# Rescaling pending sums group by group in front of the takes, in a chunked delta-rule decoder layer

### What does this kernel compute?

```python
def step(St, inp):
    kt, qt, vt, at, bt = inp
    Sk = jnp.einsum('bhij,bhj->bhi', St, kt)
    err = Sk - vt
    Sn = at[..., None] * St - (bt[..., None] * err)[..., None] * kt[:, :, None, :]
    ot = jnp.einsum('bhij,bhj->bhi', Sn, qt)
    return (Sn, ot)
S0 = jnp.zeros((Bb, H, DV, DQK), x.dtype)
_, outs = jax.lax.scan(step, S0, (tfirst(k), tfirst(q), tfirst(v), tfirst(a), beta.transpose(1, 0, 2)))
```

### What does the change do?

The rescaling leaves its place in front of the block's second half. For levels 8 and 16 it is still one instruction, now behind the masks of the next block and in front of the takes. For levels 32 and 64 each take is preceded by the rescaling of its own group of columns: 8 or 16 instructions of 128x256 instead of one of 128x2048 or 128x4096. The semaphore `rescaled` goes; VectorE waits on its own step count instead (`done`).

```diff
@@ -951,20 +951,25 @@  (take)
             if mid in RESCALED:
-                dve.wait_ge(q["rescaled"], upto("rescaled", r) + RESCALED[mid])
+                if not in_halves(m):
+                    rescale(mid, qi)
+                done()
                 dve.tensor_tensor(dst, dst, src, ALU.add).then_inc(signal, 1)
             else:
                 dve.tensor_copy(dst, src).then_inc(signal, 1)
 
-        def rescale(mid):
+        def rescale(mid, qi=None):
 
             m = lowbit(mid)
             par = mid - m
             if par:
                 wait("merged", last_step(par) + 1)
-            t = free(tot[m][:, par // m:par // m + 1, :], 0, [[0, 2], [0, m], [1, NB]])
-            reg = RP[:, :, mid:mid + m, :]
-            dve.tensor_tensor(reg, reg, t, ALU.mult).then_inc(q["rescaled"], 1)
+            row, g = tot[m][:, par // m:par // m + 1, :], groups(m)
+            if qi is None:
+                reg, t = RP[:, :, mid:mid + m, :], free(row, 0, [[0, 2], [0, m], [1, NB]])
+            else:
+                reg, t = RP[:, :, mid:mid + m, qi::g], free(row, qi, [[0, 2], [0, m], [g, NB // g]])
+            step(dve.tensor_tensor(reg, reg, t, ALU.mult))
 
@@ -987,8 +992,6 @@
             mid = 8 * (n + 1)
-            if mid in RESCALED:
-                rescale(mid)
             wait("v4_ready", n + 1)
             solve4(n, 1)
@@ -1013,6 +1016,8 @@
                 weigh_keys(n + 1)
                 mask_block(n + 1)
                 m = lowbit(mid)
+                if in_halves(m) and mid in RESCALED:
+                    rescale(mid)
                 for i in range(groups(m)):
                     take(STEP[(mid, m, 0)] + i, first=in_halves(m))
```

More of the change, by code:

```diff
@@ L200 @@
 BY_CHUNK = dict(
-    v_ready=(N8, N8 - 1), pold_ready=(N8 - 1, N8), rescaled=(len(rescaled_mids(0)), len(rescaled_mids(1))),
+    v_ready=(N8, N8 - 1), pold_ready=(N8 - 1, N8),
     kt_done=(QUADS, 0), vt_done=(QUADS, 0), kt_out=(QUADS, 0), vt_out=(QUADS, 0), st_done=(QUADS, 0),
@@ L933, in weigh_outputs @@
             dve.tensor_tensor(PR[:, 0:384], GQ[:, 0:384], Z[:, :], ALU.mult).then_inc(q["prod_ready"], 1)
-        RESCALED = {mid: i + 1 for i, mid in enumerate(rescaled_mids(ch))}
+        RESCALED = rescaled_mids(ch)
         def take(s, first=False):
```

### What does the profiler show before the change?

How to read it: one execution, slowest core, us unless ns; L and a number is a source line. 1 busy time by engine, 2 the same in 40 slices (tenths; PEclk the granted TensorE clock), 3 DMA queues, 4 the chain that set the end, 5 groups by cost and what they waited for, 6 DMA issues and landing times.

```text
span 2049.5 us, 19295 instructions
## 1 busy us (share of the span) xinstructions
PE 1508.6 (74%) x4898; PEld 907.1 (44%) x4902; DVE 1411.1 (69%) x2980; ACT 762.7 (37%) x1829; POOL 736.0 (36%) x1213
## 2 busy tenths in 40 slices
PE   6757877787778777787688777877787777627744
PEld 2235555653345555452455556533455554402222
DVE  5877677528577677458676775285776774589977
ACT  4623322246413323256233233464223223456533
POOL 0355355103155355103553551031553551016513
PEclk9879989899888989899798898998889898859977
DMA  3100000012000000021000000110000000200000
GB/s 124 39 13 1 1 1 0 1 41 62 20 1 1 1 1 0 1 72 40 12 1 1 0 1 1 41 62 21 0 1 0 1 1 0 77 0 0 0 0 21
DMA packets 11579, 34.06 MB, mean 17 GB/s; under 512 B 1864, under 2 KB 5328, under 8 KB 10448
## 3 DMA queue, kind: packets, MB, share of 16 engines
q1 hardware_dynamic: 11472, 32.84, 4.8%
HBM read 31.78 MB, written 1.05 MB: 16 GB/s over the span
## 4 chain that ended last, share of the span: by engine, by line
DVE 40%; PE 39%; issue 11%; ACT 7%; DMA 1%; POOL 1%; DVEq 0%; SPq 0%; POOLq 0%; ACTq 0%
PE psum L490 9%; DVE V L827 8%; PE psum L431 7%; DVE PD L904 4%; DVE W L908 3%; DVE m_h L1520 3%; PE psum L612 3%; PE psum L409 3%; PE psum L384 2%; PE psum L593 2%; DVE V L1008 2%; PE psum L456 2%; DVE psum L1515 2%; DVE RP L955 2%; DVE W L897 2%
## 5 line engine op out<-in xcount | busy, mean ns | idle before, releaser
L431 PE MATMUL psum<-KQ,K 128*128 128x256 f32 x640 | 295.2, 580 | 5.5 <-ACT scr L702 2.2
L827 DVE SCALAR_TENSOR_TENSOR V<-V,vec 128x512 f32<-128x512 f32 x288 | 241.4, 847 | 70.0 <-ACT V L675 62.9
L384 PE MATMUL psum<-xT,wall 128*128 128x512 f32 x512 | 248.0, 631 | 27.6 <-ACT A L662 17.2
L490 PE MATMUL psum<-scr,VT 128*128 128x128 f32 (+3 forms) x768 | 209.8, 388 | 78.5 <-issue 37.9
L955 DVE TENSOR_TENSOR RP<-RP,psum 128x128 f32<-128x128 f32 (+3 forms) x312 | 114.7, 404 | 140.5 <-PE psum L490 138.5
L431 PEld LDWEIGHTS psum<-KQ,K 128*128 128x128 f32 x640 | 164.2, 284 | 85.5 <-ACT scr L702 32.0
L490 PEld LDWEIGHTS psum<-scr,VT 128*128 128x128 f32 x768 | 131.8, 224 | 139.0 <-issue 91.9
L456 PE MATMUL psum<-cst,V 128*128 128x128 f32 x320 | 90.3, 314 | 112.7 <-DVE V L1008 58.8
L384 PEld LDWEIGHTS psum<-xT,wall 128*128 128x128 f32 x512 | 101.1, 202 | 159.4 <-issue 101.9
L713 ACT COPY VT<-psum 128x128 f32<-128x128 f32 x320 | 78.8, 270 | 242.2 <-PE psum L456 241.7
L1135 POOL TENSOR_TENSOR scr<-K,KQ 128x192 f32<-128x192 f32 (+2 forms) x192 | 118.8, 645 | 74.3 <-PE psum L409 38.2
(11 more groups left out here) (223 smaller groups left out, 3140.3 us busy)
## 6 DMA issues: line engine op xcount, KB each, us to landing
wall<-in_wall SPq DMA_DIRECT2D x32, 512.0 KB, 3.6
wall<-in_wg SPq DMA_DIRECT2D x4, 1024.0 KB, 4.8
wall<-in_wo SPq DMA_DIRECT2D x4, 1024.0 KB, 4.7
x<-in_x SPq DMA_DIRECT2D x1, 1024.0 KB, 6.0
V<-in_xT SPq DMA_DIRECT2D x1, 1024.0 KB, 7.8
f_w<-in_w1T SPq DMA_DIRECT2D x1, 1024.0 KB, 5.3
f_w<-in_w2T SPq DMA_DIRECT2D x1, 1024.0 KB, 7.4
f_w<-in_w3T SPq DMA_DIRECT2D x1, 1024.0 KB, 9.9
```

The lines of the kernel that those rows point to most:

```text
L384: mm = pe.matmul(PJ[j % 4][:, :], wall[:, hl % HALF, mat, kt, :], xc[:, kt, :], start=(kt == 0), stop=(kt == KT - 1))
L431: pe.matmul(out, kk, qq, start=True, stop=True).then_inc(q["gram_done"], 1)
L490: pe.matmul(out, VT[:, s % RV, :], rhs, start=True, stop=True, skip_group_check=True)\
L827: ins = dve.scalar_tensor_tensor(out=cv[i % 2], in0=raw[i % 2][:, B * k:B * k + CW], scalar=vec[:, g, hl, TAPS * mat + k:TAPS * mat + k + ...
```

### What were the times without the change?

| | before |
|---|---|
| time, median of 3 runs | 2046.53 us (2046.25 to 2051.34) |
| the profiled execution: own time | 2051.3 us |
| its span | 2049.5 us |
| busy: TensorE (PE) | 1508.6 us, 74% |
| busy: VectorE (DVE) | 1411.1 us, 69% |
| busy: ScalarE (ACT), GpSimd (POOL) | 762.7 us, 736.0 us |
| the chain that ended last: DVE, PE, issue, ACT | 40%, 39%, 11%, 7% |
| mean granted TensorE clock | 0.869 |

### What was predicted before the run?

A ring was taken to set each round's end: VectorE solves, TensorE turns and merges, VectorE takes. Terms of -5 (level 64), +6 (level 32), +6 (level 8) and -2 us (level 16) gave +5 us, 2051 us, range 2039 to 2062.

### Faster or slower?

The edit saved 0.7% of the run time.

| | before | after |
|---|---|---|
| time, median | 2051.3 us (2046.25 to 2055.45, 12 runs) | 2037.2 us (2023.66 to 2042.39, 12 runs) |
| the profiled execution: own time | 2051.3 us | 2040.91 us |
| its span | 2049.5 us | 2039.1 us |
| DVE busy, instructions | 1411.1 us, 2980 | 1417.8 us, 3052 |
| POOL busy | 736.0 us | 710.9 us |

The ratio is 0.993, with an interval of 0.9917 to 0.9943: 0.7% faster, where 2051 us was forecast, slightly slower than the three runs then known. VectorE is even busier than before, by 6.7 us: the gain lies in where its work stands.

The account below looks back on a forecast made before the run.

Parts of the forecast that it names:

- level 16: Fourteen sites: VectorE gets ahead, but TensorE's output products hold the next turn; an allowance of -2 us.
- strongest way to the other side: Rescaling by group costs 0.4 us, level 8's fits its gap: losses 4 us, level-64 and level-16 gains 13 us, total 2037 us.
- condition on level 8: Part of the way to 2037 us: the level-8 rescaling fits its gap in front of the takes.
- Level 8: Thirty sites: some 0.35 us lost at each of the sixteen following level 16, nothing at the others; +6 us.
- the 1.24: Level-8 rescaling takes up to 1.24 us when GpSimd works beside it, against a new gap of 0.88 us.
- Level 32: Six sites: removal frees almost nothing, the tail of takes costs 1.3 us, 0.3 us back at some sites; +6 us.
- taking the rescaling away frees little: Level 32: L889 waits 0.90 us for TensorE even behind the rescaling, so its removal frees almost nothing.
- the gaps between the merges: 0.8 us gaps, where TensorE puts a Gram product between merges, hold the rescaling by group, estimated at 0.55 us.
- Level 64: Two sites: some 3.6 us leave the path before L889, some 1.3 us come back in the takes; -5 us.

### Why was the prediction wrong?

The forecast was 2051 us, 5 us added to the 2046.53 us of the three runs then known; measured were 2037.2 us against 2051.3 for the kernel before over twelve runs, 0.7% faster. So the change was forecast at +5 us and came out at -14.

In what follows a site is a place between two blocks at which pending sums are rescaled, and its level is the number of tokens merged there. From the end of the output weighing (L933) to the next block's first instruction (L893) VectorE does the second half of its block (from L889), the products at the block's end (L914 to L1008, which make `V`) and the masks, and then takes TensorE's merges. TensorE does its output and query products in that time, and then turns `V` and merges.

**The main cause is level 16.** The forecast gave its fourteen sites 2 us in all, since TensorE's output and query products were said to hold the next turn whatever VectorE does. That step failed: it holds at five of the fourteen sites in the trace before, where these products took 4.9 us with the granted clock partly at 1.2 GHz. At nine of the fourteen sites they took 3.2 us at 2.4 GHz, and TensorE then idled, for 2.20 us at the site looked at, until VectorE had the block's values ready. At such sites the stretch from the output weighing to the next block fell from 9.2 us on average to 6.8; where TensorE was slow it stayed at 7.95 us. Over the fourteen sites the two traces differ by 20.5 us. Two runs show that it is this level: with level 16 put back in front of the second half and the rest of the change kept the kernel took 2051.66 us, no faster than before (ratio 1.0006, 0.9987 to 1.0024); with the level-16 rescaling moved and nothing else it took 2042.89 us against 2050.69 (0.9965, 0.995 to 0.9981). The size is less sure: the first of these runs says 14 us, the second 8. Which sites have TensorE at the higher clock differed from trace to trace, and that their number sets the size is argued, not shown. Why the clock differs between such sites stays open; ahead of the quick and of the slow one looked at, TensorE had idled for the same 1.44 us.

The forecast also named 2037 us, as its strongest way to the other side. That the time came out there is luck in part: this way wanted 0.4 us for a rescaling by group (it took 0.63), losses of 4 us in all (level 32 alone lost 13.4 in the traces) and gains of 13 us at levels 16 and 64 (23 in the traces). Its condition on level 8 held.

**The gain has more than one part, and the forecast knew none at its size.** The rescaling's own 1.2 us stood in front of VectorE's second half. It also pushed the products at the block's end into the time in which GpSimd multiplies the next queries, and there they took 0.73 and 0.67 us instead of 0.29 and 0.28. From L889 to the end of the masks it took 4.98 us instead of 3.95. The Trainium skill ("SBUF — State Buffer", section "Who interferes with whom") says that a VectorE instruction with two SBUF inputs contends with a GpSimd instruction that reads SBUF, and that the order of issue decides which of the two is blocked. Both inputs of these products lie in SBUF, and the trace agrees: the first of them, which began 0.15 us behind GpSimd's, took 0.73 us, and 0.29 where GpSimd began later. A third part is in TensorE: behind its 2.20 us of idle time the merges ran partly at 1.2 GHz (granted clock 0.68 at the site looked at, 1.00 after the change), which cost 0.47 us there and 3.4 us over the seven sites that show it. With GpSimd's products only held back until VectorE has finished, and the rescaling where it was, the kernel took 2037.45 us (0.9939, 0.9924 to 0.9955), as much as the change gained. That holds them back at every block, and of the 15.2 us that came off in its trace 10.0 are level 16's. With the level-16 rescaling moved as well it took 2028.1 us (0.9895, 0.9864 to 0.9926), so the instruction's own time seems to count besides, though the two intervals just touch. No run sets the part of the clock apart from the other two.

**Level 8 costs nothing.** The forecast charged 0.35 us at sixteen sites, since the rescaling had taken up to 1.24 us and the gap in front of the first takes is 0.88 us. In the new place it took 0.77 us at the site looked at and 0.74 on average (0.93 before), and the stretch from the masks to the next block stayed at 1.40 us at fourteen of the sixteen sites; at the other two the rescaling took 1.10 us and the stretch 0.24 us more. All thirty sites together changed by 0.2 us. The step that failed is the 1.24: a duration beside GpSimd's work in the old place, carried over to the new one. In the new place GpSimd works beside it too, from 606.42 to 608.99 at the site looked at, and yet it costs 0.77 us, against 0.68 where GpSimd is idle; why it costs less there is not shown.

**Level 32 was under-sized.** Its loss was put at 6 us for six sites; the traces show 13.4. That taking the rescaling away frees little was right: the second half still waited for TensorE, 2.56 us instead of 0.90 at one site. The cost of the takes was put at 1.3 us a site and measured 2.2. Two things were wrong. One rescaling by group took 0.63 us, not 0.55, so eight of them cost 5.0 us in place of one of 2.28. And the gaps between the merges did not hold it: in the program the rescaling stands behind the wait for the merge, so the first one began only when the merge was done. With it issued ahead of that wait the kernel took 2029.4 us (0.991, 0.9882 to 0.9938), but only 0.4 us a site came off at level 64 and 2.4 us in all at level 32; the rest is VectorE itself, which needs 1.3 us a group in the last groups while the merges are ready. The whole shows less of this: with the level-32 rescaling put back whole the kernel took 2032.66 us (0.9923, 0.9904 to 0.9942; the change 0.993, 0.9917 to 0.9943), so what level 32 costs in the end is not settled.

**Level 64 was right in kind.** By the forecast 3.6 us were to leave the path in front of the second half at each of two sites and 1.3 to come back in the takes, 5 us together. The traces show 3.3 less and 2.0 more, 2.8 us together.

### What carries over to other kernels?

Before a wait is called bound by one engine, look at several of its sites: here TensorE's own work in it took 3.2 us at some and 4.9 at others, and only the quick ones had anything to gain. An instruction moved on one engine also moves what follows it against the other engines: count what the next instructions will then run beside, since several short ones that each meet GpSimd's work cost more (1.03 us here) than the one long one that met it after the change (1.36 us, and 1.21 where GpSimd was idle). Count the other engine's loss too: beside that long one GpSimd's three next products took 2.27 us, and 1.55 at the same site before. And splitting one instruction into eight so that it fits gaps is paid for first in its own time (5.0 us for 2.28), and behind the wait it did not use the gaps; issued ahead of it, only 0.4 us a site came off at level 64.

### What did the runs show of the hardware?

- A quicker TensorE made the loop from VectorE through TensorE and back slower before the change: level-16 sites took 9.2 us where its products ran in 3.2 us and 7.95 where they took 4.9. GpSimd's products, which start behind them, then met VectorE's, and the way to the end of the masks took 6.06 us (6.62 at one site) instead of 5.11. The merges behind ran at a granted clock of 0.55 to 0.93 instead of 1.00, after TensorE had idled for 2.2 us or more; from the masks to the next block it then took 3.1 to 3.3 us at seven of the nine sites, against 2.85 at the slow ones.
- A rescaling of 256 elements a partition in strided groups took 0.63 us, while a product of as many contiguous elements (L1008) took 0.42; a rescaling of 2048 contiguous ones took 2.28.
- Executions of one kernel spread over 19 us after the change (2023.66 to 2042.39), the quickest with a mean granted clock of 0.879 and the slowest with 0.868.
